# Maxima of the first attention group over 1024 keys in one VectorE instruction, and a new global order

### Which function is being tuned?

```python
# x: (16, 128, 32, 32); 8 heads of 16, 1024 tokens
xs = x.reshape(b, c, s).transpose(0, 2, 1)
qkv = (xs @ W_proj + b_proj).reshape(b, s, HEADS, 3 * DIM_HEAD)
q, k, v = jnp.split(qkv, 3, axis=-1)
w = jnp.einsum('bshd,bthd->bsth', q, k) * SCALE
w = jax.nn.softmax(w, axis=2)                       # over the 1024 keys
res = jnp.einsum('bsth,bthd->bshd', w, v).reshape(b, s, 128)
x = (res @ W_out + b_out + xs).transpose(0, 2, 1).reshape(b, c, hh, ww)
# second layer: 1x1 qkv, 5x5 depthwise, grouped 1x1, ReLU linear attention, 1x1, + x
```

### What was edited?

In the first group an `mx` step now takes all 1024 keys: two matmuls fill two neighbouring banks of PSUM, and one `tensor_reduce` over both banks writes the maximum straight to `mx_col`. So 16 such reductions stand where 32 reductions and the small one over the pairs stood. The first group's blocks use three fixed pairs of banks (`mx0`+`mx1`, `st2`+`st3`, `o`+`misc`), and the other products of the front have two banks instead of three. Two tensors of PSUM are laid out anew for the pairs. A step needs both halves of `kf` now, where the first 16 needed one half alone. The other groups compute as before, but the whole list of steps is another one.

```diff
-MXG = QB * HALVES
+MXG = QB
+def mx_tiles(g):
+    return blocks(g) if g == 0 else blocks(g) * HALVES
 # Front.
-load_bias warm*4 load_x.0 warm*5 kf.0.0 k.0.0 qf.0.0 q.0.0 mx load_x.1 mx*3 v.1.0 v.0.0 mx*3 load_rest mx k.0.1 mx*3
-kf.0.1 mx*2 fills.0 mx*2 q.0.1 mx*3 load_stack.0.0.0 warm beff.0.0 w_qkv.0.0 mx*4 k.1.0 mx*3 v.0.1 load_stack.0.1.k
-mx*4 k.1.1 mx*2 fills.1 mx warm*2 v.1.1 load_stack.0.1.0 mx*3 warm*2 mxT.0.0 mx q.1.0 mx warm*2 load_stack.0.0.k mx
-q.1.1 w_proj.0.0 mx_rows.0 mx warm*5 mx*2 warm mx
+load_x.0 warm load_bias warm load_x.1 warm*6 kf.0.0 warm*2 k.0.0 kf.0.1 qf.0.0 warm load_rest q.0.0 mx*3 warm*3 k.0.1
+mx*2 load_stack.0.0.0 v.0.1 warm*2 w_proj.0.0 mx*2 q.0.1 warm w_qkv.0.0 mx*2 k.1.0 warm*3 fills.0 load_stack.0.1.k
+mx*2 beff.0.0 v.0.0 fills.1 mx*2 warm*3 mx*2 k.1.1 mx warm v.1.0 load_stack.0.1.0 mx*2 mxT.0.0 mx load_stack.0.0.k
+q.1.0 mx*2 q.1.1 mx*2 v.1.1 mx*2 warm*2 mx mx_rows.0
 # Slot 0.
-scores mx scores warm*2 mx*2 load_stack.0.0.1
+scores mx*2 scores warm mx load_stack.0.1.1
 ...
-FRONT_BANKS = ["misc", "st0", "st1"]
-FRONT_MX_BANKS = ["mx0", "mx1", "o", "st2", "st3"]
+FRONT_BANKS = ["st0", "st1"]
+PAIRS = {"mx01": ("mx0", "mx1"), "st23": ("st2", "st3"), "rest": ("o", "misc")}
+FRONT_MX_BANKS = [name for pair in PAIRS.values() for name in pair]
 ...
-                    names = FRONT_MX_BANKS
+                    pair = min(PAIRS, key=lambda x: used.get(PAIRS[x][0], -1))
+                    self.bank[step], self.bank_wait[step] = pair, last.get(PAIRS[pair][0])
+                    for name in PAIRS[pair]:
+                        last[name], used[name], held[name] = ("mx_taken", n + 1), at, at
+                        self.mx_on[name] = n + 1
+                    continue
 ...
 def mx_tile(g, j):
     if g == 0:
-        return j % QUAD, j // QUAD % (HALF // 128), j // (QUAD * HALF // 128)
+        return j % QUAD, j // QUAD, 0
 ...
-        mxs = [ctx.enter_context(nc.psum_tensor(f"mxs{i}", [128, HALF], F32)) for i in range(MX_BANKS)]
-        o_ps = ctx.enter_context(nc.psum_tensor("o_ps", [128, HALF], F32))
-        misc_bank = ctx.enter_context(nc.psum_tensor("misc", [128, HALF], F32))
+        mxs = ctx.enter_context(nc.psum_tensor("mxs", [128, MX_BANKS, HALF], F32))
+        o_misc = ctx.enter_context(nc.psum_tensor("o_misc", [128, 2, HALF], F32))
 ...
                     if g == 0:
                         wait_unit_free(pe, "qf", 0, 0)
-                        wait_unit_free(pe, "kf", 0, kh)
                         wait_bank(step)
                         rows = slice(32 * head, 32 * head + 2 * DH)
-                        pe.matmul(banks[COUNT.bank[step]], qf[rows, tile(qt)], kf[rows, half(kh)], start=True,
-                                  stop=True).then_inc(mx_full, 1)
+                        for kh in range(HALVES):
+                            wait_unit_free(pe, "kf", 0, kh)
+                            ins = pe.matmul(pair_banks[COUNT.bank[step]][:, kh, :], qf[rows, tile(qt)],
+                                            kf[rows, half(kh)], start=True, stop=True)
+                        ins.then_inc(mx_full, 1)
                         continue
 ...
                     dve.wait_ge(mx_full, n + 1)
+                    if g == 0:
+                        dve.tensor_reduce(mx_col[:, 0, at:at + 1], pair_banks[COUNT.bank[step]], AX.XY,
+                                          ALU.max).then_inc(mx_taken, 1)
+                        continue
```

More of the change, by code:

```diff
@@ L163 @@
 ALL_SLOTS = len(SLOT_LIST)
-MX_LIST = [(g, j) for g in range(ALL_GROUPS) for j in range(blocks(g) * HALVES)]
+def mx_tiles(g):
+    return blocks(g) if g == 0 else blocks(g) * HALVES
+MX_LIST = [(g, j) for g in range(ALL_GROUPS) for j in range(mx_tiles(g))]
 FIRST_VALUES = {}
@@ L184, in mx_to @@
 def mx_to(g):
-    return sum(blocks(x) * HALVES for x in range(g))
+    return sum(mx_tiles(x) for x in range(g))
 SCHEDULE = """
 # Front.
-load_bias warm*4 load_x.0 warm*5 kf.0.0 k.0.0 qf.0.0 q.0.0 mx load_x.1 mx*3 v.1.0 v.0.0 mx*3 load_rest mx k.0.1 mx*3
-kf.0.1 mx*2 fills.0 mx*2 q.0.1 mx*3 load_stack.0.0.0 warm beff.0.0 w_qkv.0.0 mx*4 k.1.0 mx*3 v.0.1 load_stack.0.1.k
-mx*4 k.1.1 mx*2 fills.1 mx warm*2 v.1.1 load_stack.0.1.0 mx*3 warm*2 mxT.0.0 mx q.1.0 mx warm*2 load_stack.0.0.k mx
-q.1.1 w_proj.0.0 mx_rows.0 mx warm*5 mx*2 warm mx
+load_x.0 warm load_bias warm load_x.1 warm*6 kf.0.0 warm*2 k.0.0 kf.0.1 qf.0.0 warm load_rest q.0.0 mx*3 warm*3 k.0.1
@@ L195 @@
+mx*2 load_stack.0.0.0 v.0.1 warm*2 w_proj.0.0 mx*2 q.0.1 warm w_qkv.0.0 mx*2 k.1.0 warm*3 fills.0 load_stack.0.1.k
+mx*2 beff.0.0 v.0.0 fills.1 mx*2 warm*3 mx*2 k.1.1 mx warm v.1.0 load_stack.0.1.0 mx*2 mxT.0.0 mx load_stack.0.0.k
+q.1.0 mx*2 q.1.1 mx*2 v.1.1 mx*2 warm*2 mx mx_rows.0
 # Slot 0.
-scores mx scores warm*2 mx*2 load_stack.0.0.1
+scores mx*2 scores warm mx load_stack.0.1.1
 # Slot 1.
-scores mx scores mx weigh mx*2 load_stack.1.0.k mx
+scores mx*2 scores weigh mx
 # Slot 2.
-scores scores mx weigh mx*3
+scores mx scores mx*3
@@ L201 @@
 # Slot 3.
-scores scores mx*2 weigh mx*2
+scores mx weigh mx padding mx scores mx
 # Slot 4.
-scores scores mx*3 weigh mx*2
+scores mx*2 load_stack.0.0.1 weigh mx scores mx
 # Slot 5.
-scores mx scores mx weigh mx mxT.0.1
+scores mx*3 scores mx weigh*2 mx*2 mxT.0.1
 # Slot 6.
-scores scores mx*2 mx_rows.1 weigh mx*2
+scores scores mx weigh mx*2 mx_rows.1
 # Slot 7.
-scores scores mx*2 weigh mx*2
+scores scores mx*2 weigh mx*3
 # Slot 8.
-scores scores mx*2 load_stack.0.1.1 load_conv_w weigh o_copy.0 den_out.0 pw_full mx*3
+scores scores mx*2 weigh mx o_copy.0
@@ L213 @@
 # Slot 9.
-scores scores conv_w mx weigh mx*3
+scores mx scores mx*3
 # Slot 10.
-scores scores mx*2 weigh mx
+scores mx weigh scores mx load_stack.1.0.0 mx*2
 # Slot 11.
-scores mx*3 scores mx
+scores mx den_out.0 scores mx weigh mx
 # Slot 12.
-scores mx weigh mx scores mx*2
+scores scores mx*3 den_inverse.0 weigh mx*2
 # Slot 13.
-scores mx*2 scores mx weigh mx den_inverse.0 den_back.0
+scores scores mx*2 weigh mx*2 load_stack.1.0.k mx den_back.0 den_spread.0
 # Slot 14.
-scores scores padding mxT.0.2 mx*2 weigh*2 mx_rows.2 mx*3 den_spread.0
+scores scores mxT.0.2 weigh mx mx_rows.2
@@ L225 @@
 # Slot 15.
-scores scores mx*2 weigh mx*2
+scores scores mx*3 normed.0 weigh*2 mx*2
 # Slot 16.
-scores mx scores mx*2 weigh o_copy.1 mx den_out.1
+scores mx scores mx*2 weigh o_copy.1 mx
 # Slot 17.
-scores mx*3 scores mx
+scores mx scores mx*2 weigh mx*2 den_out.1 den_inverse.1 den_back.1 den_spread.1
 # Slot 18.
-scores den_inverse.1 mx weigh*2 den_back.1 normed.0 mx scores mx*3
+scores scores mx*3 load_stack.1.1.0 weigh mx
 # Slot 19.
-scores mx scores weigh
+scores scores mx*3 weigh mx
 # Slot 20.
-scores mx*3 weigh den_spread.1 normed.1 scores
+scores mx*2 scores mx weigh normed.1
@@ L237 @@
 # Slot 21.
-scores mx*2 wout.0.0 mx*2 scores qkv.0.2 load_stack.1.0.0 mx
+scores mx*2 pw_full wout.0.0 scores mx load_stack.1.1.k
 # Slot 22.
-scores mx mxT.0.3 scores mx pool.0.0.1*3 weigh*2 mx_rows.3 mx*2
+scores mx qkv.0.2 mx*2 dve.0.0.1 pool.0.0.1 scores mxT.0.3 mx weigh*2 mx pool.0.0.1*2 mx pool.0.0.1 mx_rows.3
 # Slot 23.
-scores scores mx qkv.0.0 mx dve.0.0.1 mx dve.0.0.0 load_stack.1.0.1
+scores scores mx*2 qkv.0.0 mx
 # Slot 24.
-scores pool.0.0.1 weigh pool.0.0.0 mx*2 scores
+scores mx scores mx pool.0.0.0 mx weigh mx*2 dve.0.0.0 pool.0.0.0 qkv.0.4 dve.0.0.2 mx
@@ L245 @@
 # Slot 25.
-scores load_stack.1.1.k mx*2 weigh mx*2 o_copy.2 pool.0.0.1 qkv.0.4 mx scores mx den_out.2
+scores scores pool.0.0.2 mx*2 weigh o_copy.2 mx*2
 # Slot 26.
-scores mx*3 dve.0.0.2 scores mx weigh mx pool.0.0.2*2
+scores den_out.2 mx dve.0.0.2 pool.0.0.2 scores pool.0.0.2 mx pool.0.0.2 weigh mx pool.0.0.2
 # Slot 27.
-scores mx pool.0.0.0 scores pool.0.0.1 mx den_inverse.2 mx weigh mx
+scores den_inverse.2 mx*2 scores pool.0.0.2 dve.0.0.1 mx weigh*2 mx*2
 # Slot 28.
-scores mx scores mx*2 weigh dve.0.0.1 pool.0.0.0 pool.0.0.1 mx*3
+scores scores mx*3 weigh pool.0.0.1
@@ L253 @@
 # Slot 29.
-scores load_stack.1.1.0 scores mx weigh mx*2 pool.0.0.2*2
+scores dve.0.0.2 mx scores mx rnm.0.0 pool.0.0.0 mx dve.0.0.2
 # Slot 30.
-scores scores mxT.1.0 mx mx_rows.4 pool.0.0.2*2 dve.0.0.0 weigh*2 den_back.2 mx*2
+scores pool.0.0.2*2 scores mx mxT.1.0 pool.0.0.0 load_conv_w pool.0.0.0 mx weigh*2 mx*2 den_back.2
 # Slot 31.
-scores scores mx*2 pool.0.0.1*2 weigh den_spread.2 pool.0.0.0 mx*3 weigh o_copy.3 mx den_out.3
+scores mx_rows.4 mx*2 scores mx weigh mx den_spread.2 mx*2 pool.0.0.0 pool.0.0.1 weigh o_copy.3 mx*2
@@ L259 @@
 # Slot 32.
-scores mx scores mx rnm.0.1 mx*2 pool.0.0.2 den_inverse.3
+scores den_out.3 scores mx*2 dve.0.0.1 rnm.0.1 den_inverse.3 normed.2
 # Slot 33.
-scores scores mx*2 pool.0.0.1 weigh pool.0.0.0 normed.2 mx den_back.3 rnm.0.0
+scores scores mx*3 pool.0.0.0*2 weigh den_back.3
 # Slot 34.
-scores mx pool.0.0.2 mx scores mx weigh mx*2 pool.0.0.0 mx
+scores pool.0.0.0 mx*2 scores mx den_spread.3 mx pool.0.0.0 weigh load_stack.1.1.1 mx
 # Slot 35.
```

(95 more changed lines are left out.)

### Where does the old version spend its time?

One profiled execution on the slowest core, in us unless ns is written; L12 is line 12 of the kernel. 1 busy time (PEld: TensorE's weight loads), 2 busy tenths in 40 slices (PEclk: granted clock), 3 DMA queues, 4 the chain that ended last, 5 costly groups with the idle time before them and its releaser, 6 DMA issues.

```text
span 338.8 us, 6457 instructions; the slowest of 8 cores (336.5 to 338.8 us)
## 1 busy us (share of the span) xinstructions
PE 333.2 (98%) x2248; PEld 150.7 (44%) x2248; DVE 282.9 (84%) x526; ACT 234.6 (69%) x346; POOL 141.2 (42%) x146
## 2 busy tenths in 40 slices
PE   8999999999999999999999999999999999999996
PEld 3533532223232333223333543355556568656784
DVE  3588988888887668887788999989999897999874
ACT  2473855565556488987889998878898684755342
POOL 4636630001400023565545794996721042386410
PEclk9888888888888888888899999999999999999999
DMA  5349360010022106103310512332037001400001
GB/s 127 81 105 138 48 129 6 1 51 3 1 18 17 47 19 133 41 0 20 27 36 3 127 36 16 90 72 17 1 70 166 17 2 45 96 2 2 32 34 62
DMA packets 18960, 16.43 MB, mean 49 GB/s; under 512 B 8640, under 2 KB 15088, under 8 KB 18928
## 3 DMA queue, kind: packets, MB, share of 16 engines
q1 hardware_dynamic: 18504, 16.02, 24.9%
q10 hardware_dynamic: 424, 0.00, 0.1%
HBM read 1.76 MB, written 1.05 MB: 8 GB/s over the span
## 4 chain that ended last, share of the span: by engine, by line
PE 85%; SPq 7%; ACT 3%; DVE 2%; issue 2%; DMA 1%; POOL 0%; ACTq 0%; POOLq 0%; DVEq 0%
PE o_ps L1271 16%; PE st L1253 15%; PE mxs L1230 12%; SPq L867 6%; PE misc L1112 5%; PE misc L1230 4%; PE st L1112 3%; PE misc L1080 2%; PE st L1016 2%; PE mxs L1222 2%; PE misc L1206 2%; PE st L1222 2%; PE misc L1095 1%; PE misc L1074 1%; PE st L1140 1%
## 5 line engine op out<-in xcount | busy, mean ns | idle before, releaser
L1000 POOL TENSOR_TENSOR dw<-dw,dw_product 128x448 f32<-128x448 f32 (+3 forms) x94 | 108.7, 1169 | 124.3 <-ACT dw_product L1410 84.0
L1548 DVE TENSOR_REDUCE mx_half<-mxs 128x1 f32<-128x512 f32 x188 | 123.7, 683 | 22.7 <-PE mxs L1230 18.8
L1371 ACT ACTIVATE probs<-st 128x1024 f32<-128x1024 f32 x86 | 85.0, 1023 | 31.7 <-PE st L1253 31.3
L1253 PE MATMUL st<-q_stack,k_stack 99*128 99x512 bf16 (+1 forms) x320 | 78.6, 362 | 0.7 <-DMA q_stack<-mx_part 0.7
L1592 DVE SCALAR_TENSOR_TENSOR dw<-padded,w_dw_sb,dw 128x448 f32<-128x448 f32 (+3 forms) x106 | 70.4, 701 | 1.9 <-POOL dw L1000 0.6
L1230 PE MATMUL mxs<-k_stack,q_stack 96*128 96x512 bf16 x174 | 65.9, 417 | 0.0
L1410 ACT ACTIVATE dw_product<-padded,w_dw_sb 128x448 f32<-128x448 f32 (+3 forms) x94 | 58.4, 662 | 5.2 <-POOL dw L1000 4.9
L1271 PE MATMUL o_ps<-probs,v_sb 128*32 128x512 f32 (+1 forms) x432 | 49.9, 560 | 0.0
L1253 PEld LDWEIGHTS st<-q_stack,k_stack 99*128 99x128 bf16 x320 | 31.9, 102 | 34.5 <-issue 20.7
L1230 PEld LDWEIGHTS mxs<-k_stack,q_stack 96*128 96x128 bf16 x174 | 16.7, 102 | 47.2 <-DVE mx_half L1548 31.4
L1548 DVE TENSOR_REDUCE mx_half<-misc 128x1 f32<-128x512 f32 x45 | 30.8, 685 | 6.6 <-PE misc L1230 5.8
(11 more groups left out here) (245 smaller groups left out, 403.9 us busy)
## 6 DMA issues: line engine op xcount, KB each, us to landing
q_stack<-dw SPq DMA_DIRECT2D x48, 64.0 KB, 2.6
k_stack<-dw SPq DMA_DIRECT2D x24, 128.0 KB, 4.6
k_stack<-padded SPq DMA_DIRECT2D x32, 81.0 KB, 2.1
k_stack<-padded SPq DMA_DIRECT2D x16, 126.0 KB, 2.4
k_stack<-padded SPq DMA_DIRECT2D x16, 72.0 KB, 2.1
x_all<-in_x SPq DMA_DIRECT2D x4, 256.0 KB, 4.5
o_spread<-o_sb SPq DMA_DIRECT2D x24, 32.0 KB, 3.2
out<-x_all SPq DMA_DIRECT2D x3, 256.0 KB, 2.0
```

Of the source, the lines that this page charges most:

```text
L1000: pool.tensor_tensor(acc, acc, dw_product[:, adds % PRODUCTS, 0:n], ALU.add).then_inc(pool_adds, 1)
L1253: ins = pe.matmul(to, k_stack[0:STACK + PARTS, b, quad * QUAD + h, tile(kt)], q_stack[0:STACK + PARTS, hf, quad * QUAD + h, at], start=Tru ...
L1371: act.activation(probs_of(s, i), st[:, heads, :], ACT.Exp, scale=SCALE).then_inc(probs_ready, 1)
L1548: dve.tensor_reduce(mx_half[:, g % 2, at, kh:kh + 1], banks[COUNT.bank[step]], AX.X, ALU.max).then_inc(mx_taken, 1)
```

### How fast was the old version?

| | before |
|---|---|
| median of 3 runs | 340.38 us (340.36 to 347.93) |
| the profiled execution, its own time | 340.56 us |
| its span, slowest core (2) | 338.8 us (cores 336.5 to 338.8) |
| mean granted TensorE clock, each core | 0.909 to 0.910 |
| PE busy | 333.2 us (98%) |
| DVE busy | 282.9 us (84%) |
| ACT busy | 234.6 us (69%) |
| POOL busy | 141.2 us (42%) |

### What did the forecast say?

The prediction took VectorE to pace the kernel in the front, expected the front 1.3 us shorter and nothing from clock or new order: 340.4 - 1.3 = 339.1 us, between 336.3 and 341.3 us.

### What happened to the run time?

Change in run time: -3.9%.

The kernel after takes 328.03 us (median of 4 runs, 325.73 to 348.32 us), the kernel before beside it 340.64 us. The ratio is 0.961, with a 95% interval of 0.9545 to 0.9675: faster by 3.9%. In the longest run of the kernel after one pair, cores 4 and 5, had a mean clock of 0.91 and took 346.6 and 346.0 us, where the other six took 321.6 to 324.8 us.

The account below looks back on a forecast made before the run.

Parts of the forecast that it names:

- the low clock: TensorE's clock, 0.81 until about 172 us and full after it, was expected to rise at about the same time: no gain.
- 1.3 us shorter: Net claim for the front, up to the first scores: 1.3 us shorter, a gain that should reach the kernel's end.
- The size of the reduction: In the front, one VectorE reduction over 1024 elements was estimated at about 1.21 us, 16 of them at 19.4 us.
- the saving on VectorE: In the front, 16 wide reductions of 19.4 us replace 21.98 us of VectorE work: 2.6 us less.
- The later start of the first reduction: Needing both key halves, the front's first reduction starts at about 13.5 us rather than 11.5 us, partly paid back.
- in the front VectorE paces the kernel: Up to the first scores at 44.12 us, VectorE's reductions set the pace; transpose, split and DMA can only follow them.
- nothing on average: The new order of steps behind the front was expected to change nothing on average, with a scatter of 1 to 2 us.
- waits in turn of TensorE and VectorE: Rival in the front: fixed bank pairs cause waits, first scores 2 us later, kernel 342.4 us; no separate chance given.

### Why was the prediction wrong?

The prediction was 339.1 us; measured were 328.0 us. The direction was right by luck, for the wrong reason, and the time lies 8 us under the range.

**The main cause: TensorE's clock was not lowered.** In the kernel before the granted clock fell to 0.81 of 2.4 GHz at 10.1 us (core 2), in the first burst of maxima behind four f32 products that followed one another without a filler, and came back at 172.2 us. In the kernel after no core of the profiled execution fell to that level. The prediction took the low clock for a given ("I expect to rise at about the same time, which gives neither side anything"), and that is the step that failed. What it is worth shows in the kernel before itself. The clock falls for pairs of neighbouring cores (0 and 1, 2 and 3, and so on), and one pair or another is spared in many executions. Over 24 executions 74 of 96 pairs fell, 72 of them to a mean clock of 0.91; the cores of these took 337.4 us (median), those of the spared pairs 314.0 us. That is 23.4 us. In the kernel after 1 of 16 pairs fell. The time is that of the slowest core, and in each of the 24 executions at least one pair had fallen, so the fall sets the time of every run of the kernel before. With full clock on both sides the change is a loss of 8.8 us (core medians 322.8 us against 314.0 us).

**What in the change kept the clock.** The new order of the front is enough: with the new order alone on the old code no pair of 16 fell, and the kernel took 320.8 us. The new slots are not what does it: with the old front ahead of them 33 of 40 pairs fell, and it took 340.8 us. The head of the new front sets filler matmuls between the f32 products of x; with three such fillers put into the old kernel, and nothing else, no pair of 16 fell and it took 316.9 us. Three fillers less ahead of the products spared 14 of 16 pairs of the old kernel too. It isn't that TensorE idles there, for the kernel after kept its clock with its own gap filled (325.5 us). The wide reductions act on the clock as well. In the old order, with the second product of the keys ahead of the maxima, at most 3 of 32 pairs fell to 0.81, but most cores fell to half of 2.4 GHz for 34.1 us, and the kernel took 341.3 us. So the order is enough but not the only way. Whether it is the mixed work, the shifted start of the burst or its other banks by which the fillers act was not taken apart. Shown is that they act, and that TensorE has three matmuls more to do in that stretch, not fewer.

The Trainium skill ("TensorE: Matmul & The Clock Gate", Seeing it yourself) describes a limiter of peak current that takes a die to 13/16 of 2.4 GHz once a third core of it runs dense matmuls, and holds it there while the load lasts. The level agrees with the trace (0.81). One of the 24 executions of the kernel before agrees in the rest too: all four cores of one die had a mean clock of 0.82 and took 367 to 369 us. The others do not: pairs of cores of one die were at 0.91 and at 1.00 in the same execution, and in the trace the level ended after 162 us with TensorE as busy as before. By that rule the kernel after should have fallen too, and 15 of its 16 pairs did not.

**The front got longer, not 1.3 us shorter.** The first scores start at 45.8 us (median of the cores) instead of 42.2 us. The size of the reduction was right (1.22 us measured for 1024 keys, 1.21 us estimated), and so was the saving on VectorE (2.5 us measured, 2.6 us expected). The later start of the first reduction was mis-sized: it was put at 2 us, and over the eight cores it went from 10.4 to 13.75 us (medians), 3.35 us later. What failed above that is the step "in the front VectorE paces the kernel": with wide steps, which take all 1024 keys at once, TensorE does. Compared in the new order with the clock at full speed (from 4.4 and 6.0 us on), the first scores of core 3 came at 41.2 us with narrow steps of 512 keys and at 45.4 us with wide ones. VectorE's waits for maxima before 40 us were 3.1 us in four waits with narrow steps; with wide ones they are, on core 3 (us in total, times, longest us):

```profile
DVE mx_col L1569 <- PE st L1241: 3.8, 3, 2.2
DVE mx_col L1569 <- PE mxs L1241: 2.7, 2, 1.5
DVE mx_col L1569 <- PE o_misc L1241: 1.4, 2, 0.8
```

That is 7.9 us, 4.8 us more. TensorE's timeline says why (start, us, what). Core 3 with wide steps, two of them (two heads, 1024 keys each):

```profile
22.91 0.69 PE L1241 MATMUL st<-probs 32*128 32x512 f32 x1
22.93 0.69 PE L1241 MATMUL o_misc<-probs 32*128 32x512 f32 x1
...
24.84 1.12 PE L1032 MATMUL st<-x_all,conv_w 128*128 128x512 f32 x2
```

and with narrow steps in the same place of the same order, four of them (four heads, 512 keys each):

```profile
21.96 0.69 PE L1224 MATMUL st<-probs 32*128 32x512 f32 x1
21.97 0.70 PE L1224 MATMUL mxs<-probs 32*128 32x512 f32 x2
22.15 0.66 PE L1224 MATMUL o_ps<-probs 32*128 32x512 f32 x1
...
23.17 1.13 PE L1018 MATMUL st<-x_all,conv_w 128*128 128x512 f32 x2
```

The same number of scores takes TensorE 1.93 us (22.91 to 24.84) instead of 1.21 us (21.96 to 23.17), since both halves of one head use the same 32 rows of the array and follow one another, while four heads run side by side. A wide step ties the work of VectorE to two banks and, with that, the order on TensorE to one head. The Trainium skill ("TensorE: Matmul & The Clock Gate", Why this matters for your kernels) says that matmuls with few rows run at once where each lies in a row group of its own; these rows agree. Over the kernel, at full clock, the wide reductions cost 5.2 us: the cores took 317.6 us (median) with the new order alone and 322.8 us with the whole change.

**The new order, "nothing on average", cost 3.6 us at full clock with narrow steps.** The cores took 314.0 us with the old order and 317.6 us with the new one; with the old front and the new slots the spared cores took 315.7 us, so 1.7 us belong to the slots and 1.9 us to the front. With wide steps it cost nothing: the cores that kept full clock took 323.0 us in the old order (with the second product of the keys moved ahead of the maxima), near the 322.8 us of the new one.

The account, in medians of the cores' spans: 337.4 - 23.4 (clock) + 3.6 (order) + 5.2 (wide reductions) = 322.8 us. The last two terms hold in this sequence; the other way round the wide reductions cost 9 us and the order nothing. The slowest core and the start and end of the measured time add 5.2 us to that in the median run, and 3.2 us in the kernel before. In the profiled execution the two slowest cores, 325.4 and 326.5 us, are the two whose TensorE ran at half clock until 10.7 and 10.9 us, after idling 0.6 and 1.4 us ahead of the first f32 product (core 4 idled 0.9 us too and had full clock from 5.9 us on, so idling does not decide it alone); with three fillers more in that place every core took 323.1 to 323.9 us and the kernel 2.5 us less. The rival that the prediction named, waits in turn of TensorE and VectorE, was real, and larger than it said: the first scores came 3.6 us later and not 2 us. It is still the smaller term beside the clock.

### What carries over to other kernels?

Where a trace shows a clock below full for a long stretch, ask what the engine did in the few us before it fell, and compare the cores: spared cores of the same execution tell at once what the clock is worth. Count fallen pairs over several executions, since one execution says little. Try small changes of that stretch, fillers between the heavy products first, before any larger change, and judge a larger change only against the old kernel at the same clock: here three fillers bring 22.6 us (316.9 us beside 339.5 us), and the whole change, which has such fillers too, ends 8.7 us behind them (core medians 322.8 and 314.1 us). And before one engine's instruction is made wider, look at what its new shape forces on the engine that feeds it.

### What did the runs show of the hardware?

The level of 0.81 came for pairs of neighbouring cores, not for single cores, and lasted 161.4 to 162.0 us in the kernel before and 159.5 to 160.1 us with the old front and the new slots, with TensorE busy all through and after it. It began in the first 11.2 us on the profiled cores that had it, and did not come a second time in a profiled execution. One execution of the kernel before, not a profiled one, went otherwise: the four cores of one die had a mean clock of 0.82, so that the level held for nearly the whole run, and they took 367 to 369 us where a pair with 0.91 took 337 us.

A second level, 0.50, held for 34.1 us on seven of eight cores in the run with the wide reductions alone, there also on single cores of a pair, and cost about 16 us (338.2 against 321.9 us on cores 0 and 1). On core 6 of the kernel after TensorE was at that level at the start, until 10.9 us: the two matmuls of an f32 product took 1.83 us before that moment and 1.02 us after it.

A VectorE reduction of 128x1024 f32 over two banks of PSUM took 1.22 us, one of 128x512 over one bank 0.681 us.
